# Moving the query's transpose and row-term matmul up among the key chunks of an attention loop

### What does this kernel compute?

```python
kvx = jnp.einsum('bsi,oi->bso', cond, w_kv_x)
kx, vx = jnp.split(kvx, 2, axis=-1)
kx = _ln(kx.reshape(b, sc, g, d), kxln_w, kxln_b)
...
qx = _ln(qx, qxln_w, qxln_b)
scores = jnp.einsum('bsghd,btgd->bghst', q, k) * scale
p = jax.nn.softmax(scores, axis=-1)
return jnp.einsum('bghst,btgd->bsghd', p, v)
```

### Which lines change?

On TensorE `turn_query(n + 2)` goes from behind `keys(n + 3, 2)` to ahead of `keys(n + 3, 1)`, and `row_term(n + 2)` from the end of the pass to between `keys(n + 3, 1)` and `keys(n + 3, 2)`. VectorE's `query_out` and ScalarE's `row_out` move up with them. No instruction is added or removed.

```diff
@@ tensor() @@
                     else:
                         own_scores(u)
+                if v and r:
+                    turn_query(n + 2)
                 if k:
                     keys(n + 3, 1)
+                if r:
+                    row_term(n + 2)
+                if k:
                     keys(n + 3, 2)
-                if v and r:
-                    turn_query(n + 2)
                 if s:
                     turn_prob(n + 1, 0)
                     turn_prob(n + 1, 1)
                 if k:
                     keys(n + 3, 3)
-                if r:
-                    row_term(n + 2)
@@ vector() @@
                     else:
                         own_less_maximum(u)
+                    if r:
+                        query_out(n + 2)
                 if k:
                     keys_low(n + 3, 1)
                 if 3 <= n + 4 < G_:
...
                 if k:
                     keys_low(n + 3, 2)
-                if v and r:
-                    query_out(n + 2)
                 if s:
                     prob_low(n + 1, 0)
                     prob_low(n + 1, 1)
@@ scalar() @@
                 if k:
                     keys_high(n + 3, 2)
+                if r:
+                    row_out(n + 2)
                 if s:
                     prob_high(n + 1, 0)
                     prob_high(n + 1, 1)
                 refill(6)
                 if k:
                     keys_high(n + 3, 3)
-                if r:
-                    row_out(n + 2)
                 refill(7)
```

### What does the profiler show before the change?

The page is one execution under the profiler, slowest core; times in us unless marked ns, Lnnn a source line. Parts: engine busy times, 40 slices in busy tenths (PEclk is TensorE's granted clock), DMA queues, the critical chain, the costliest instruction groups (busy, mean ns, idle before and its releaser), DMA issues. The chain is left out here.

```text
span 2220.9 us, 30639 instructions
## 1 busy us (share of the span) xinstructions
PE 1962.6 (88%) x10424; PEld 1658.7 (75%) x10424; DVE 1149.7 (52%) x2672; ACT 938.3 (42%) x1787; POOL 675.6 (30%) x707
## 2 busy tenths in 40 slices
PE   3898999999999999999999999999999984658758
PEld 3677888888888888888888888888888873532537
DVE  6564454445543554355344545443553445977854
ACT  3553344434433443344344434443443334617221
POOL 3324543222322332223222322223232323510331
PEclk9999999999999999999999999999999997979769
DMA  5675344424432433344233424343432225500020
GB/s 190 196 241 163 100 139 123 155 86 145 119 105 81 139 116 118 98 140 149 81 110 110 141 86 134 118 132 90 139 116 81 71 71 200 201 21 3 1 76 19
DMA packets 213130, 255.73 MB, mean 115 GB/s; under 512 B 62120, under 2 KB 132392, under 8 KB 212464
## 3 DMA queue, kind: packets, MB, share of 16 engines
q1 hardware_dynamic: 202480, 252.92, 36.8%
q10 hardware_dynamic: 8448, 0.43, 0.2%
q0 software_dynamic: 2048, 0.43, 0.1%
HBM read 222.32 MB, written 30.83 MB: 114 GB/s over the span
## 5 line engine op out<-in xcount | busy, mean ns | idle before, releaser
L564 PE MATMUL u_ps<-ctxN_hi,pt_hi 128*128 128x512 f32 (+1 forms) x832 | 345.9, 416 | 66.0 <-ACT row_term L963 63.8
L478 PE MATMUL kx_ps<-ctxT_hi,wk_hi 128*128 128x400 f32 (+1 forms) x1024 | 368.6, 360 | 16.9 <-DVE ctxT_lo L288 15.6
L480 PE MATMUL kx_ps<-ctxT_lo,wk_hi 128*128 128x400 f32 (+1 forms) x1024 | 355.0, 347 | 0.0
L482 PE MATMUL kx_ps<-ctxT_hi,wk_lo 128*128 128x400 f32 (+1 forms) x1024 | 354.8, 346 | 0.0
L759 DVE TENSOR_TENSOR pt_lo<-t_ps,pt_hi 128x512 fp32r<-128x512 f32 (+1 forms) x256 | 144.4, 585 | 367.1 <-ACT pt_hi L970 367.1
L565 PE MATMUL u_ps<-ctxN_lo,pt_hi 128*128 128x512 f32 (+1 forms) x832 | 329.3, 396 | 0.0
L566 PE MATMUL u_ps<-ctxN_hi,pt_lo 128*128 128x512 f32 (+1 forms) x832 | 328.9, 395 | 0.0
L970 ACT ACTIVATE pt_hi<-t_ps 128x512 fp32r<-128x512 f32 (+1 forms) x256 | 125.8, 523 | 393.7 <-PE t_ps L548 393.6
L935 ACT ACTIVATE kx_hi<-kx_ps 128x400 fp32r<-128x400 f32 (+1 forms) x256 | 129.1, 504 | 347.5 <-PE kx_ps L482 346.3
L697 DVE TENSOR_TENSOR kx_lo<-kx_ps,kx_hi 128x400 fp32r<-128x400 f32 (+1 forms) x256 | 146.8, 573 | 242.5 <-ACT sq L937 242.4
L564 PEld LDWEIGHTS u_ps<-ctxN_hi,pt_hi 128*128 128x128 f32 (+1 forms) x832 | 156.9, 189 | 107.5 <-issue 67.3
(11 more groups left out here) (248 smaller groups left out, 3647.0 us busy)
## 6 DMA issues: line engine op xcount, KB each, us to landing
rstd_bc<-scratch_rstd SPq DMA_DIRECT2D x64, 804.0 KB, 5.5
stage<-in_ctx_t SPq DMA_DIRECT2D x96, 267.0 KB, 4.4
stage<-in_ctx_n SPq DMA_DIRECT2D x96, 256.0 KB, 3.9
wk_hi<-scratch_wk_s SPq DMA_DIRECT2D x56, 256.0 KB, 2.7
wk_lo<-scratch_wk_s SPq DMA_DIRECT2D x56, 256.0 KB, 3.0
wv_hi<-scratch_wv_s SPq DMA_DIRECT2D x56, 256.0 KB, 3.5
wv_lo<-scratch_wv_s SPq DMA_DIRECT2D x56, 256.0 KB, 4.2
scratch_own_rows<-out_sb SPq DMA_DIRECT2D x32, 256.0 KB, 3.0
```

The costliest lines, as they stand in the source:

```text
L478: PE.matmul(kx_ps[:, j % 2, 0:w], wk_hi[:, g % 2, i, :], ctxT_hi[:, i, c0:c0 + w], start=(i == 0), stop=False)
L480: PE.matmul(kx_ps[:, j % 2, 0:w], wk_hi[:, g % 2, i, :], ctxT_lo[:, i, c0:c0 + w], start=False, stop=False)
L482: mm = PE.matmul(kx_ps[:, j % 2, 0:w], wk_lo[:, g % 2, i, :], ctxT_hi[:, i, c0:c0 + w], start=False, stop=(i == C - 1))
L564: PE.matmul(u_ps[:], pt_hi[0:w, t % 2, cols], ctxN_hi[0:w, y, :], start=(y == 0), stop=False)
```

### How long did it take before?

| | before |
|---|---|
| median of 3 runs | 2224.81 us (2222.23 to 2224.9) |
| the profiled execution's own time | 2222.23 us |
| span of the profile | 2220.9 us |
| TensorE busy | 1962.6 us, 88% |
| VectorE busy | 1149.7 us, 52% |
| ScalarE busy | 938.3 us, 42% |
| GpSimd busy | 675.6 us, 30% |
| mean granted TensorE clock | 0.963 |

### What did the forecast say?

TensorE was taken as the main loop's bound. 1.28 - 1.03 = 0.25 us more in each of 62 passes gives 15 us, plus a little for pipeline restart and refill passes: 2243 us, between 2222 and 2262.

### Did it help?

The kernel now needs 0.68% more time.

| | before | after |
|---|---|---|
| median | 2223.52 us (2221.68 to 2224.9, 4 runs) | 2238.56 us (2236.84 to 2240.96, 4 runs) |
| span of the profile | 2220.9 us | 2237.0 us |
| TensorE busy | 1962.6 us | 1975.3 us |

The ratio is 1.0068, 95% interval 1.0051 to 1.0087: 15 us slower. The granted TensorE clock is 1.00 over the main loop in both traces (350 to 1797 us before, 350 to 1810 us after), so what follows on the loop is not a matter of the clock.

A forecast was written before the change was run, and what follows sets the result against it.

The forecast's parts named there:

- The wait that was to vanish: At the head of values, TensorE's wait for ScalarE's copy of the row term vanishes: 1.03 us a pass, minus 64 us.
- The wait that was to come: Right behind the own matmuls, the transpose of the query waits for q_n and loads weights: about 1.28 us a pass.
- in the shadow: The moved ScalarE and VectorE instructions (0.18 and 0.40 us) only change places, covered by a key chunk on TensorE.
- One step: Nothing shortens the chain to q_n on VectorE and GpSimd, since it hangs on the scores of the same pass.
- The way to the other side: At the transpose, q_n is ready or nearly so in most passes, saving 64 us: 2161 us; chance of faster 0.11.

### Why was the prediction right?

It forecast 2243 us, slower, as the balance of two waits; measured were 2238.56 us, 15.0 us over the kernel before. The one wait vanished and the other came, as it said; that the sizes left so nearly its 15 us was luck, as the balance below shows.

**The main cause.** TensorE works in program order, and the change put the transpose of the query in front of a key chunk where its input q_n is not ready. The transpose waits 76.0 us in 62 passes; one of these waits, 2.4 us in the last of the passes, was there before, and the other 61 are new, 73.6 us or 1.21 us each. With the transpose and the row term each one key chunk later, and everything else as changed, these 61 waits are gone and the kernel takes 2153.4 us. With the transpose alone early it takes 2298.4 us, 75 us over the kernel before: that is its price by itself. Bringing the row term forward too takes 60 us back (2298.4 to 2238.6). 75 minus 60 is the measured 15 us. This agrees with the Trainium skill, "PSUM — Partial Sum Buffer", section "Engine vs sequencer instructions": matmuls start and complete in program order, while weight loads may run ahead. The trace has the key matmul behind the waiting transpose at 1050.16, just after it (1050.08), though it does not use q_n.

**The wait that was to vanish did.** The prediction took 63.8 us as the wait of values for the copy of the row term, and said that the key chunks between the row term and values would cover it. The first matmul of values now waits 1.5 us in all, and for something else.

**The wait that was to come did.** It was put at 1.28 us a pass, out of three passes of the old timeline: the time between the end of the own matmuls and the end of q_n, 1.14 us on average, and 0.14 us to load the query as weights. Measured were 1.21 us of idle time. The load did not add its 0.14 us to it: in the pass shown above, q_n ends at 1050.02, the load starts at 1050.07 and the transpose is recorded from 1050.08.

**Both terms were read as idle time, and both are larger from start to start.** Between the start of the own matmuls and the first matmul of the next key chunk lay 0.37 us before (1043.78 to 1044.15) and 1.85 us after (1048.31 to 1050.16): plus 1.48. From the last key matmul to values lay 1.49 us before and 0.18 after:

```profile
1025.30 0.34 PE L482 MATMUL kx_ps<-ctxT_hi,wk_lo 128*128 128x400 f32 x1
...
1025.48 0.28 PE L523 MATMUL u_ps<-cols,q_f 128*128 128x1 f32 x2
...
1026.79 0.47 PE L564 MATMUL u_ps<-ctxN_hi,pt_hi 128*128 128x512 f32 x1 [1.03 <-ACT row_term L963]
1027.10 0.39 PE L565 MATMUL u_ps<-ctxN_lo,pt_hi 128*128 128x512 f32 x1
```

(the timeline before) and

```profile
1057.72 0.34 PE L482 MATMUL kx_ps<-ctxT_hi,wk_lo 128*128 128x400 f32 x1
1057.90 0.39 PE L564 MATMUL u_ps<-ctxN_hi,pt_hi 128*128 128x512 f32 x1
1058.13 0.39 PE L565 MATMUL u_ps<-ctxN_lo,pt_hi 128*128 128x512 f32 x1
```

(the timeline after). The second matmul follows the first by 0.31 us before and by 0.23 after, so this end of the pass gives back 1.31 + 0.08 = 1.39 us. What is left is the row term, which now parts two key chunks:

```profile
1052.24 0.35 PE L482 MATMUL kx_ps<-ctxT_hi,wk_lo 128*128 128x400 f32 x1
1052.43 0.28 PE L523 MATMUL u_ps<-cols,q_f 128*128 128x1 f32 x2
1052.57 0.43 PE L478 MATMUL kx_ps<-ctxT_hi,wk_hi 128*128 128x400 f32 x1
1052.84 0.35 PE L480 MATMUL kx_ps<-ctxT_lo,wk_hi 128*128 128x400 f32 x1
```

From 1052.24 to 1052.84 pass 0.60 us, where two steps of an unbroken stream take 0.36: plus 0.24. The transpose no longer stands ahead of the turned probabilities, where it had taken 0.12 us (0.30 us from the last key matmul at 1022.12 to them at 1022.42, against 0.18 now).

That is one pass. Over 61 passes of the two traces, from the first matmul of values to the same matmul 61 passes on, the loop grew from 1601.9 to 1618.2 us. The rest of the span changed by less than 1 us. Added up from the starts of TensorE's matmuls, it divides so:

| stretch of the pass | before | after | difference |
|---|---|---|---|
| last own matmul to the second key matmul behind it | 22.8 us | 115.1 us | +92.3 |
| from there to the end of these two key chunks | 253.4 us | 267.8 us | +14.4 |
| last key matmul to the turned probabilities | 17.7 us | 11.0 us | -6.7 |
| last key matmul of the pass to the second of values | 109.6 us | 25.1 us | -84.5 |
| all the rest | 1198.4 us | 1199.1 us | +0.7 |

The second line holds two things. The row term costs more than the single pass showed: with the row term back at the end of the pass the stretch took 244.9 us, 22.9 us less. Against this, a third wait went away: the kernel before stood about 0.98 us in each of 7 passes for a context piece that VectorE was still splitting (15.6 us in 8 waits, against 9.5 us in one, ahead of the loop). It is missing in both kernels in which TensorE stands for q_n, and it is there (15.2 us in 8) in the kernel with the transpose and the row term one key chunk later; so it was the stop that gave VectorE the time.

The prediction's terms were 1.28 and 1.03 us a pass; from start to start they are 1.51 and 1.39. It gave the row term among the key chunks no price of its own, and that cost 0.38; it left out what the transpose's old place gave back, 0.11 us, and the context pieces, 0.14. That these errors cancel was luck: its 0.25 us a pass stands against a measured 0.27 (16.3 / 61). Nor was VectorE's reader wholly in the shadow: the row term waited for it 4.3 us in 16 places.

**One step was wrong.** The prediction said that nothing could shorten the chain to q_n, since it hung on the scores of the same pass. The statistics need only the query as loaded. They come late because VectorE's program has them behind the softmax bias. With the statistics moved ahead of the low half of the turned values, and TensorE's order left alone, the wait for q_n fell from 76.0 to 1.6 us and the kernel took 2188.7 us. The forecast did not suffer, because the change leaves VectorE's order there as it was.

**The way to the other side.** It was priced at 2161 us, for the case that q_n is there in time. The condition was false for the place that the change chose, and the price fair: one chunk later the condition is true and the kernel took 2153.4 us. That is 85 us under the kernel after, though only 73.6 us of idle time went: from start to start the stop, with the transpose in it, had cost 92.3 us over 61 passes, and the later places of the transpose and the row term cost some 6 us elsewhere.

### What carries over to other kernels?

For an instruction that is moved up on an in-order engine, look in the old trace at two times: when the engine will reach the new place, and when the input was ready. Here 2.2 us of key matmuls stood on the right or the wrong side of a 1.2 us gap, and one chunk's difference in place was worth 85 us. Where the input is late, ask next whether it waits for data or only for its turn on another engine. And after a stop is taken away, look for what it had hidden: with the query's statistics early, TensorE stood 28.5 us for VectorE's backlog in the passes that refill the context, where the stop had left 4.3 us. Last, when a forecast is the small difference of two large terms, add up every place that the change touches, over many passes, before calling the agreement a confirmation.

### What did the runs show of the hardware?

A stop of TensorE cost more than its idle time, as the matmuls on its two sides no longer overlapped. In the kernel before, the first key matmul started at 1044.15, 0.18 us ahead of the recorded end of the own matmuls (1043.78 + 0.55). In the kernel after, the transpose started 1.22 us behind that end, and the key matmul 0.08 us later. Together 0.18 + 1.22 + 0.08 = 1.48 us, by which the place grew from start to start.

Another step was long whether TensorE had waited or not: the first one behind a change from shorter matmuls to key matmuls or to values. Behind the stop the second key matmul started 0.27 us after the first, against 0.18 in the stream. It is the same 0.27 behind the row term of one column (1052.57 to 1052.84), and 0.26 in the kernel before behind the own matmuls (1044.15 to 1044.41), and nothing waited at either. The second matmul of values came 0.31 us after the first behind a stop, and 0.32 us behind a transposed probability without one (1030.97 to 1031.29, kernel before), against 0.23 in the stream. The Trainium skill, "TensorE: Matmul & The Clock Gate", section "Step-by-step: what each phase is for", says that the drain of one matmul overlaps the fill of the next, so that one standing alone shows what a stream hides; that the extra here is just this drain no run shows.
